# The attention output of a metaformer block, transposed and normalised one group of keys earlier in each window's slot

### What does this kernel compute?

```python
qw = to_win(q) * scale
kw = to_win(k)
lepe = conv_general_dilated(vwin, cw, (1, 1), 'SAME', feature_group_count=cb) + cbias
attn = softmax(einsum('whnd,whmd->whnm', qw, kw), axis=-1)
o = einsum('whnm,whmd->whnd', attn, vw) + lepe
...
att = concatenate([x1, x2], axis=2) @ w_proj + b_proj
```

### What does the change do?

The four transposes of the finished window's output (`turn_out`, TensorE) move from behind the second step of the third group to the end of the second group, behind the v projection and the transpose of the maximum rows. VectorE's reciprocal and multiplication on them (`normalise`) move to the same group, and the output's PSUM bank takes its number there. Nothing is computed differently.

```diff
 def bank_order():
-                if g == 2 and t.F:
+                if g == 1 and t.F:
                     v["out", t.nF] = nv
                     nv += 1
...
 # TensorE, slot(t)
                         step(t, 2 * g + 1)
-                        if g == 2 and t.F:
-                            turn_out(t)
                         if g == 0 and t.P:
                             project_qk(t)
                         if g == 1 and t.L:
                             project_v(t)
                         if g == 1 and t.R:
                             turn_max(t)
+                        if g == 1 and t.F:
+                            turn_out(t)
...
 # VectorE, slot(t)
                         if g == 0 and t.R:
                             split_max(t)
-                        if g == 2 and t.F:
+                        if g == 1 and t.F:
                             normalise(t)
```

### What did one profiled run look like?

The page is one execution under the profiler, slowest core; times in us unless marked ns, Lnnn a source line. Parts: engine busy times, 40 slices in busy tenths (PEclk is TensorE's granted clock), DMA queues, the critical chain, the costliest instruction groups (busy, mean ns, idle before and its releaser), DMA issues. The chain is left out here.

```text
span 5857.4 us, 112536 instructions
## 1 busy us (share of the span) xinstructions
PE 5433.4 (93%) x31662; PEld 1941.6 (33%) x31662; DVE 4546.2 (78%) x11509; ACT 3744.8 (64%) x8085; POOL 3680.4 (63%) x6550
## 2 busy tenths in 40 slices
PE   5999998978999998969999989879999989789898
PEld 3222222443222223442222224332222234344443
DVE  6999996557999994559999975579999955477776
ACT  5777885336777883357778863267778843355555
POOL 5888884136888882148888851268888831366666
PEclk6999999987999999969999999979999999899889
DMA  3222221122222221122222211222222211111111
GB/s 73 42 42 42 43 42 41 49 60 44 43 42 43 42 43 43 42 67 43 43 43 42 42 42 43 52 56 43 42 42 42 43 41 48 37 47 47 40 39 33
DMA packets 330230, 262.75 MB, mean 45 GB/s; under 512 B 89744, under 2 KB 288208, under 8 KB 329680
## 3 DMA queue, kind: packets, MB, share of 16 engines
q1 hardware_dynamic: 329680, 256.35, 19.1%
HBM read 69.39 MB, written 50.33 MB: 20 GB/s over the span
## 5 line engine op out<-in xcount | busy, mean ns | idle before, releaser
L1105 DVE TENSOR_REDUCE mx<-ps 128x1 f32<-128x512 f32 x4096 | 2601.5, 685 | 256.4 <-PE ps L643 246.3
L910 ACT ACTIVATE work<-ps 128x512 f32<-128x512 f32 x4096 | 2232.6, 601 | 674.1 <-PE ps L635 654.7
L643 PE MATMUL ps<-work 64*128 64x512 f16 x4096 | 1576.9, 389 | 38.0 <-DMA work<-parts 30.6
L629 PE MATMUL ps<-work 64*128 64x512 f16 x4096 | 1234.2, 382 | 5.4 <-issue 4.4
L635 PE MATMUL ps<-work 64*128 64x512 f16 x4096 | 1216.7, 378 | 0.0
L1405 POOL TENSOR_TENSOR cv_acc<-cv_acc,cv_tmp 128x192 f32<-128x192 f32 (+1 forms) x1792 | 1127.8, 629 | 0.0
L1399 POOL TENSOR_SCALAR cv_tmp<-vT,cw 128x192 f32<-128x192 f32 (+1 forms) x2048 | 899.7, 442 | 319.9 <-POOL cv_acc L1405 319.9
L672 PE MATMUL ps<-work,vaug 128*20 128x512 f32 x8192 | 1080.6, 599 | 18.8 <-ACT o_sb L922 10.5
L973 ACT ACTIVATE work<-ps,cols 128x512 f32<-128x512 f32 x512 | 352.5, 688 | 757.9 <-PE ps L762 754.3
L1314 POOL TENSOR_TENSOR lnr<-mv,konst 128x4 f32<-128x4 f32 (+1 forms) x224 | 45.9, 205 | 1049.5 <-DVE mv L1055 1049.5
L629 PEld LDWEIGHTS ps<-work 64*128 64x128 f16 x4096 | 234.4, 94 | 1179.4 <-ACT work L910 867.2
(11 more groups left out here) (131 smaller groups left out, 7123.3 us busy)
## 6 DMA issues: line engine op xcount, KB each, us to landing
work<-parts SPq DMA_DIRECT2D x4096, 32.0 KB, 2.0
work<-in_x SPq DMA_DIRECT2D x128, 128.0 KB, 2.8
xn_scratch<-work SPq DMA_DIRECT2D x128, 128.0 KB, 2.4
imgT<-xn_scratch SPq DMA_DIRECT2D x128, 128.0 KB, 2.8
imgT<-in_x SPq DMA_DIRECT2D x128, 128.0 KB, 2.7
x_scratch<-imgT SPq DMA_DIRECT2D x128, 128.0 KB, 2.3
att<-x_scratch SPq DMA_DIRECT2D x32, 512.0 KB, 4.3
out<-work SPq DMA_DIRECT2D x32, 512.0 KB, 3.4
```

What stands on the lines that cost most here:

```text
L629: pe.matmul(a_bank(n), kcat[rows, t.T.q, h, P * i:P * i + P], qcat[rows, t.T.q, h, :], start=True, stop=False, tile_position=(HALF * odd, ...
L643: pe.matmul(v_bank(n), qcat[rows, win.q, mh, P * mi:P * mi + P], kcat[rows, win.q, mh, :], start=True, stop=True, tile_position=(HALF * od ...
L910: act.activation(probs[:, (U * t.nT + u) % PROBS, :], a_bank(n), ACT.Exp).then_inc(s_ae, 1)
L1105: dve.tensor_reduce(mx[:, win.q % 2, odd, 0, unit:unit + 1], v_bank(n), AX.X, ALU.max, negate=True) \
```

### How fast was the old version?

| | before |
|---|---|
| median of three runs | 5864.52 us |
| profiled execution, its own time | 5859.41 us |
| its span in the profile | 5857.4 us |
| TensorE (matmul) busy | 5433.4 us, 93% |
| VectorE busy | 4546.2 us, 78% |
| ScalarE busy | 3744.8 us, 64% |
| GpSimd busy | 3680.4 us, 63% |
| granted TensorE clock, mean | 0.943 |

### Did it help?

The edit hardly moved the run time (+0.47%).

| | before | after |
|---|---|---|
| median of 17 runs | 5856.97 us | 5884.98 us |
| ratio to before, 95% interval | | 1.0047 (1.0033 to 1.0061) |
| span of the profiled execution | 5857.4 us | 5896.3 us |
| TensorE busy | 5433.4 us | 5422.0 us |
| granted TensorE clock, mean | 0.943 | 0.941 |

The change makes the kernel 28 us slower, 0.47%. The predicted 5915 us was on the right side, and the measured time lies in the range, but the loss is a little over half of the 51 us forecast. Of the 30 us between 5915 and 5885 us, 7.5 us are the time before the change, which the sum took as 5864.52 us from three runs and which is 5856.97 us over 17; the rest is the loss itself.

What follows compares the result with a forecast made beforehand. The prediction took TensorE to bound the attention: per window, 0.5 us added in the second group less 0.3 us saved in the third, about 0.2 us. Over 256 windows that is 51 us, giving 5915 us, range 5868 to 5960 us.

Steps and rivals of the forecast that it cites:

- 51 us forecast: Whole kernel: each of 256 windows loses about 0.2 us (0.5 added, 0.3 saved), 51 us in all.
- TensorE bounds the attention: Attention: TensorE is busy 199.95 of 200 us, so work that only changes its place there saves nothing by itself.
- the exponentials hold the product back: Third group's second step: exponentials end 1.73 us after its start, so only 0.15 to 0.30 of 0.59 us come back.
- the 1.51 us: Without the third group's transposes, TensorE would reach the values product 1.51 us after the second step's start, 0.59 us earlier.
- VectorE's delay: VectorE, with three banks, follows the two steps in a row with at most a small delay, hidden by the product's wait.
- the price of the transposes in their new place: Second group, behind the maximum rows' transpose: the four transposes add 0.43 to 0.59 us, low end if change-over is shared.
- the hand-over from ScalarE: With a short hand-over after the exponentials' end at 1.73 us, the values product starts at 1.8 to 1.95 us.
- A loss of over 0.5%: Whole kernel: the change makes it slower by over 0.5%, given a chance of 0.72.
- The way to the other side: Exponentials do not hold the product, transposes cost 0.43 us: 0.16 us saved per window, about 5824 us; no separate chance given.

### Why was the prediction right in its direction and wrong in its size?

**The main cause, shown.** The four transposes of the output had filled time in which TensorE would otherwise have waited for ScalarE. The slot of a window has four groups of two score steps each. In the third group, ScalarE needs 1.73 us from the start of the second step to the end of that step's two exponentials, and the values product that reads them comes after only one more step, which TensorE can finish 1.50 us after that start. With the transposes in between, TensorE came to the product at 2.10 us and never waited. After the change it waits, and starts at 1.78 us. So it gets back 0.32 us for the transposes taken out there, and pays 0.44 us for them in the second group: 0.12 us lost in each of 256 windows, 31 us by the trace and 28 us by the clock. TensorE's wait for the exponentials grew from 8.0 to 61.4 us over the kernel. With those two exponentials done on half of their columns, the changed kernel took 5813.09 us and not 5884.98 us, while the kernel before, with the same halving, stayed at a ratio of 1.0002 (0.9992 to 1.0012).

**Right: TensorE bounds the attention, so moving work saves nothing by itself.** In 200 us it was busy for 199.95 us before and for 196.90 us after, at a granted clock of 1.00 in both. One matmul more in each window cost 46 us in the kernel before. The Trainium skill (Perfetto Trace Analysis, Identifying the Most-Contended Engine) warns that matmul busy share is no good measure of how close a kernel is to roofline, the time that the hardware's peak rates would allow. The trace agrees: at 199.95 of 200 us the order of before still held 0.16 us in each slot that another order could save, since the changed order took 12.88 us a slot and not 13.04 us once the halved exponentials had removed its wait.

**Right: the exponentials hold the product back.** The prediction argued that ScalarE ends 1.73 us after the step's start, while TensorE, without the transposes, would reach the product after 1.51 us. The product started after 1.78 us with the wait, and after 1.50 us with the exponentials halved. A second test agrees: with one score matmul issued twice in front of the waiting product, which cost the kernel before 0.20 us in each window, the changed kernel stayed at a ratio of 1.0033 (1.0005 to 1.0061), against 1.0047 (1.0033 to 1.0061) for the change alone.

**Right by luck: the 1.51 us.** The prediction subtracted the transposes' 0.59 us from 2.10 us and left the rest as it was. Two things changed there. The third group's second step, now followed by another step and not by transposes, took 0.66 us and not 0.75 us. The step behind it took 0.84 us up to the product and not 0.76 us, because, by the profile, its second half waited for VectorE to free a bank. The two differences, a little under 0.1 us each, cancel.

**Right: VectorE's delay stays hidden.** The prediction expected at most a small delay on VectorE's three banks, covered by the product's wait. VectorE now stands idle for 0.40 us before the reciprocal in the second group, and its bank comes free late enough to delay a weight load on TensorE by 0.09 us. Both remain when the exponentials are halved (0.36 us and 0.09 us), and the time is gained all the same. The 0.09 us are hidden only as long as the product waits for ScalarE longer than that; no run took them away.

**Wrong, and the step that failed: the price of the transposes in their new place.** The prediction expected 0.43 to 0.59 us for them in the second group, the low end if the change from one kind of matmul to the next were shared with the transpose before them, and took 0.5 us for its sum. It measured 0.44 us, the low end: about 0.1 of the 0.15 us below 0.59 us is the way back to the score matmuls, which the transpose before them had already paid. This is the larger part of the error in the net: 0.06 us in each of 256 windows, 15 us.

**Wrong: the hand-over from ScalarE.** The prediction put the product 0.07 to 0.22 us after the exponentials' end, so that 0.15 to 0.30 us would come back. It came 0.05 us after them, and 0.32 us came back where the sum had 0.3. This is another 5 us. That it is so little is luck too: the sum took the upper end of its own 0.15 to 0.30 us and gave no reason, and the middle would have given a loss of 70 us. Together the two terms turn a predicted net of 0.2 us in a window into 0.12 us, and 51 us into 31 us. A loss of over 0.5% was called the likeliest case; it measured 0.47%, with an interval (0.33 to 0.61%) on both sides of that line. With a net that is the difference of two larger terms, an error of 0.06 us in one of them was a third of the answer.

**The way to the other side.** The prediction's rival was that the exponentials would not hold the product and the transposes would cost only 0.43 us in the second group, so that 0.16 us would be saved in each window, for about 5824 us. Half of it came true, the price. With the exponentials halved, so that the other half held too, the slot was 0.16 us shorter than before, and the kernel took 5813.09 us, 44 us less than before. This sum, too, rests on the two differences that cancel.

### What carries over to other kernels?

Where an engine issues its work in order, a piece of work that stands between a producer's input and the consumer of its result covers the producer's latency, and it is not free to move, even on an engine that is busy all the time. Before moving it, take the latency of the round trip (here 1.78 us from the step's start over the end of the exponentials to the product) and the work that is left in between (1.50 us): the difference, 0.28 us, is a new wait, and only what is moved beyond that wait comes back, here 0.32 us of 0.60. Where the answer is a small difference of two terms, read each of them from the closest row, since the middle of a wide bound can be off by as much as the answer.

### What did the runs show of the hardware that was not expected?

Passing from one kind of matmul to another has a price of its own on TensorE. In the third group after the change, the next step's first score matmul follows 702.97 - 702.31 = 0.66 us after the step before it began; in front of transposes (710.49 - 709.74) or a values product a step took 0.75 us. Score steps are fp16 on half of the rows, the work behind them fp32; which of the two properties costs the 0.09 us was not separated.

The low price of the transposes in the larger block can be taken apart by the starts of the matmuls. In the third group, before the change, the four started within 0.39 us and the next step followed 0.20 us after the last, 0.59 us in all. In the second group the first follows the transpose of the maximum rows after 0.12 us, the four start within 0.33 us, and the next step follows after 0.20 us. That is 0.65 us, of which 0.22 us had been there already, from that transpose to the next step. So 0.06 us are saved in front of the second transpose, and about 0.1 us because the way back to the score matmuls was already paid. The weight loads before the change:

```profile
710.49 0.42 PEld L715 LDWEIGHTS ps<-ident,o_sb 128*128 128x128 f32 x4 [0.42 <-issue]
```

And the rows in the second group after it:

```profile
713.08 0.09 PEld L697 LDWEIGHTS ps<-ident,mx 128*32 128x32 f32 x1 [0.41 <-issue]
...
713.09 0.47 PEld L715 LDWEIGHTS ps<-ident,o_sb 128*128 128x128 f32 x4
...
713.20 0.60 PE L715 MATMUL ps<-ident,o_sb 128*128 128x128 f32 x4
...
713.73 0.09 PEld L629 LDWEIGHTS ps<-work 64*128 64x128 f16 x1 [0.17 <-issue]
```

Before the change the first weights of the output's transposes began to load when their matmul started (710.49). After it they begin to load 0.01 us after the load for the maximum rows, 0.11 us ahead of their matmul, while that transpose (from 713.08, 0.28 us long) still runs. The Trainium skill (TensorE: Matmul & The Clock Gate, Part 2: What happens when you issue a matmul) states that TensorE can pull a weight load ahead of running matmuls, and the trace agrees. That the earlier load is what saves the 0.06 us fits this and was not tested.

The hand-over from ScalarE to TensorE was also shorter than allowed for: 0.05 us from the end of the exponential (703.45 + 0.59 = 704.04) to the start of the product (704.09).
